# Decay sums turned channel-major, output product in three fp32r products, and a new order behind the value product

## Chip, cores and metric

The kernel runs on one core of a Trainium2 chip. The metric is device time in microseconds (us) of one execution; less is better. A traced execution gives the rows shown below. Matrix products run on TensorE (PE); VectorE (DVE), ScalarE (ACT) and GpSimd (POOL) do the elementwise work, SyncE (SP) issues most DMAs.

## What is computed

The input x has 8 sequences of 1024 tokens with 512 channels. First a residual step adds a projection of the normalised x and a smoothed patch embedding that depends on the lengths; then a gated linear attention with 8 heads of 64 follows, with a dense branch and a branch routed over 4 experts. Cut to what matters:

```python
x = x + depool(ctx, lens) + rmsnorm(layernorm(x)) @ W_in.T + b_in
h = layernorm(x)
q1, k1, v = h @ Wq, h @ Wk, h @ Wv
q2, k2 = h @ Wqa @ Wqb, softmax(h @ Wka @ Wkb)
gk1, gk2 = log_sigmoid(h @ Wg1a @ Wg1b + bg1) / 16, log_sigmoid(h @ Wg2a @ Wg2b + bg2) / 16
# per head, in chunks of 64 tokens; once dense, once for each expert with fac / mask
g = cumsum(gk); qg = q * exp(g); kg = k * exp(-g)
o = tril(qg @ kg.T) @ v + qg @ S
S = S * exp(g_last) + (k * exp(g_last - g)).T @ v
o = o * rsqrt(mean(o * o) + eps) * norm_w * silu(h @ Wga @ Wgb)
x = x + o @ Wo
```

## The kernel before

The 8192 tokens are 64 tiles of 128 tokens (a tile holds two chunks of 64). The program is written by hand with one instruction stream per engine and semaphores between them (`at(engine, semaphore, tile)` waits until a tile has reached a point). All five streams run the same `step(i, u)`: in one step, tile a = i goes through the first part (normalise x, smooth the patches, W_in product, new x), tile b = i - 1 through the projections and gates, and tile c = i - 2 through attention, state and output product. Four steps are written out, the middle runs in a loop of two steps, two steps drain. Each engine takes its stream strictly in order, so the order of the source lines is the schedule.

A prologue centres the weights and splits most of them into a high and a low fp32r part; `times` (L689) then makes a product of three fp32r products. The output weights `wo_s` stay fp32 (L1007 scales them).

The PE order of one step: attention of routed keys (L707), low products (L692 to L694 with `low_hi`), transpose of `xs` (L680), boundary products (L773, L774), which need VectorE's `tri_bound` (L1034), dense attention (L707), low transposes (L782), Wq, gates, Wk, up products, `own` (L713), `dense` (L720), `routed(0)` (L728), running sum 1 (L820: the fixed triangular matrix is the loaded operand and gate_l streams, tokens stay in the partitions), `routed(1)`, running sum 2 (L826), Wv, depool (L843), `kv` of routed keys (L850), W_in, `kvd` of dense keys (L862), small end-of-chunk sums (L867, L869), transposes of o_n, of the decayed queries and keys (L680), half of the output product (L894), transpose of the new x, the other half (L901).

VectorE multiplies the queries by the exponentials of the sums (L1186, L1190) and makes `kt2` (L1231), GpSimd makes `kt1` (L448) and `e2m` (L452), all token-major; ScalarE copies the turned results out of PSUM (L615 to L622) and takes the exponentials (L576 to L582, L605, L608). At the end of VectorE's step stand the new x (L1243), its statistics (L1246 to L1254), `dec_first` (L1258), `xn_lo` (L1263), the residual sum (L1268), and in the next step `tri_bound` (L1034). GpSimd ends its step with `rs2` (L461) and the product of the whole state with `dec` (L465). `v_e` (L594) on ScalarE waits for `kv` of the tile ahead, since kv reads the old `v_e`.

## Time and profile before

| | us |
|---|---|
| time, median of 3 runs | 2476.96 (2476.94 to 2478.38) |
| the profiled execution | 2478.13 |
| span of its instructions | 2476.0 |
| PE busy in it | 2398.0 (97%) |
| VectorE busy | 1953.2 (79%) |
| ScalarE busy | 1214.5 (49%) |
| GpSimd busy | 1079.2 (44%) |

The mean granted clock of TensorE is 0.99 of full speed. The chain of waits that ended last is 96% PE. Busy time is a share of the span; which wait ends last is read per step, from the rows below. In the timelines a PE product in fp32 is two instructions, and neighbouring instructions overlap by 0.05 to 0.2 us.

### The profile page before, as it was taken

What the parts mean: (1) busy time and instruction counts of PE and PEld (TensorE: products, weight loads), DVE (VectorE), ACT (ScalarE), POOL (GpSimd) and SP (SyncE); (2) the same over time, 40 slices, a digit from 0 to 9 for tenths busy, and PEclk for the clock granted to TensorE, in tenths of its full rate; (3) what the DMA queues carried; (4) which work ended last, traced back from release to release, by engine and by line L of the source; (5) the groups of instructions that cost most, each with busy time, mean ns of one, the idle gap of its engine ahead of it and who ended that gap; (6) DMA issues with size and microseconds to landing.
All of it is one profiled execution on the core that took longest, in us unless ns stands there. A gap on an engine that the chain in (4) does not pass through costs nothing.

```text
span 2476.0 us, 47861 instructions
## 1 busy us (share of the span) xinstructions
PE 2398.0 (97%) x16047; PEld 1728.3 (70%) x16047; DVE 1953.2 (79%) x4332; ACT 1214.5 (49%) x2387; POOL 1079.2 (44%) x804
## 2 busy tenths in 40 slices
PE   3599999999999999999999999999999999999997
PEld 2377777777777777777777777777777777777775
DVE  6687787787787787787788788778778778778775
ACT  2254555555455455455455455455455545545542
POOL 1235435444444444444443543543544444444452
PEclk9799999999999999999999999999999999999998
DMA  4223223323323323322322322322322332332320
GB/s 130 26 38 44 26 38 42 25 38 42 30 35 42 32 33 41 42 23 40 42 24 39 42 25 39 42 25 38 42 25 38 42 28 36 42 31 34 41 17 9
DMA packets 44976, 91.09 MB, mean 37 GB/s; under 512 B 9044, under 2 KB 9140, under 8 KB 44952
## 3 DMA queue, kind: packets, MB, share of 16 engines
q1 hardware_dynamic: 39904, 89.20, 28.7%
q10 hardware_dynamic: 5048, 1.59, 0.3%
q8 instruction: 13, 0.21, 0.0%
q14 instruction: 11, 0.09, 0.0%
HBM read 57.22 MB, written 16.78 MB: 30 GB/s over the span
## 4 chain that ended last, share of the span: by engine, by line
PE 96%; DVE 3%; POOL 0%; ACT 0%; issue 0%; SPq 0%; DMA 0%; DVEq 0%; POOLq 0%
PE pair_r L692 11%; PE pair_r L694 10%; PE pair_r L693 10%; PE pair_a L707 6%; PE pair_o L713 5%; PE pair_a L850 5%; PE pair_o L894 5%; PE pair_o L901 4%; PE pair_o L720 3%; PE pair_z L820 3%; PE pair_z L826 3%; PE pair_a L728 3%; PE pair_o L867 2%; PE pair_r L728 2%; PE pair_a L680 2%; PE pair_o L869 2%
## 5 line engine op out<-in xcount | busy, mean ns | idle before, releaser
L439 POOL TENSOR_TENSOR o<-o,g_silu 128x512 f32<-128x512 f32 x64 | 101.4, 1584 | 770.7 <-ACT o_n L586 770.7
L416 POOL TENSOR_TENSOR rs_a<-var_a,minus_half 128x2 f32<-128x2 f32 x64 | 45.0, 704 | 457.4 <-DVE var_a L1075 457.4
L594 ACT ACTIVATE v_e<-pair_r,onehot_rs 128x512 f32<-128x512 f32 x256 | 155.0, 689 | 128.8 <-PE pair_a L850 128.8
L1231 DVE SCALAR_TENSOR_TENSOR kt<-e2m,fac,k_rec 128x512 f32<-128x512 f32 x64 | 109.1, 1705 | 74.4 <-POOL e2m L452 74.4
L707 PEld LDWEIGHTS pair_a<-q_t,k_t 64*128 64x128 f32 x2048 | 124.3, 187 | 53.4 <-issue 49.4
L707 PE MATMUL pair_a<-q_t,k_t 64*128 64x128 f32 x2048 | 148.7, 285 | 1.9 <-DVE pair_a L1038 1.4
L465 POOL TENSOR_TENSOR state<-state,dec 128x1280 f32<-128x1280 f32 x64 | 149.0, 2328 | 2.4 <-DVE state L1236 2.4
L421 POOL TENSOR_TENSOR state<-state,dec_first 128x1280 f32<-128x1280 f32 x64 | 149.4, 2334 | 0.3
L527 ACT CAST xhat_hi<-pair_o 128x512 fp32r<-128x512 f32 x64 | 37.4, 585 | 226.1 <-PE pair_o L680 226.1
L599 ACT COPY o_t<-pair_a 128x512 f32<-128x512 f32 x64 | 37.4, 585 | 224.2 <-PE pair_a L680 224.2
L1263 DVE TENSOR_TENSOR xn_lo<-pair_z,xn_hi 128x512 fp32r<-128x512 f32 x64 | 44.3, 692 | 125.0 <-ACT xn_hi L627 125.0
L713 PEld LDWEIGHTS pair_o<-v,att 128*128 128x128 f32 x1024 | 120.7, 194 | 25.2 <-issue 23.6
L713 PE MATMUL pair_o<-v,att 128*128 128x64 f32 x1024 | 129.6, 280 | 1.4 <-DVE att L1094 1.4
L850 PE MATMUL pair_a<-v_e,kt 128*64 128x256 f32 x1024 | 125.6, 388 | 3.3 <-DVE o L1182 3.3
L692 PE MATMUL pair_r<-wv_hi,xn_hi 128*128 128x512 f32 x256 | 126.7, 495 | 0.0
L1147 DVE SCALAR_TENSOR_TENSOR gate_l<-gate_l,pair_z 128x1024 f32<-128x1024 f32 x64 | 78.1, 1221 | 60.0 <-ACT gate_l L557 60.0
L850 PEld LDWEIGHTS pair_a<-v_e,kt 128*64 128x64 f32 x1024 | 68.1, 137 | 79.4 <-issue 47.9
L894 PE MATMUL pair_o<-wo_s,o_t 128*128 128x512 f32 x256 | 121.9, 599 | 0.7 <-ACT o_t L599 0.7
L901 PE MATMUL pair_o<-wo_s,o_t 128*128 128x512 f32 x256 | 120.4, 593 | 0.0
L452 POOL TENSOR_TENSOR e2m<-k_exp,e2m 128x512 f32<-128x512 f32 x64 | 111.7, 1745 | 0.0
L692 PE MATMUL pair_r<-wq_hi,xn_hi 128*128 128x512 f32 x256 | 111.4, 435 | 0.0
L692 PE MATMUL pair_r<-w_in_hi,xhat_hi 128*128 128x512 f32 x256 | 109.3, 427 | 0.0
(370 smaller groups left out, 7535.1 us busy)
## 6 DMA issues: line engine op xcount, KB each, us to landing
ctx<-in_ctx SPq DMA_DIRECT2D x64, 512.0 KB, 3.6
xs<-in_x SPq DMA_DIRECT2D x64, 256.0 KB, 3.7
depool_last<-depool SPq DMA_DIRECT2D x64, 256.0 KB, 11.1
out<-x_late SPq DMA_DIRECT2D x64, 256.0 KB, 2.0
ctx<-in_L_xattn_W_in SPq DMA_DIRECT2D x1, 1024.0 KB, 6.6
wo_s<-in_L_ffn_Wo SPq DMA_DIRECT2D x4, 256.0 KB, 9.2
q<-in_L_ffn_Wq SPq DMA_DIRECT2D x2, 256.0 KB, 10.6
b_in_s<-in_L_xattn_b_in ACTq DMA_DIRECT2D x1, 256.0 KB
```

Of the source, the lines that this page charges most:

```text
L421: g.tensor_tensor(state[:, :, :, :], state[:, :, :, :], dec_first[:, pc, :, :].unsqueeze(3).to_broadcast([P, PAIRS, SLOTS, DK]), ALU.mult) ...
L465: g.tensor_tensor(state[:, :, :, :], state[:, :, :, :], dec[:, pc, 1, :, :].unsqueeze(3).to_broadcast([P, PAIRS, SLOTS, DK]), ALU.mult).th ...
L594: last = sc.mul(v_e[:, e, :], bank[3][:, :], onehot_rs[:, e:e + 1])
L692: mm(dst, x_hi[:, k, :], w_hi[:, k, :], start=(k == 0), stop=False)
L693: mm(dst, x_hi[:, k, :], w_lo[:, k, :], start=False, stop=False)
L694: return mm(dst, x_lo[:, k, :], w_hi[:, k, :], start=False, stop=(k == KC - 1))
L707: last = mm(pair_a[:, j, pr * P:(pr + 1) * P], kt[rows(j), pr, :], qt[rows(j), pr, :], start=first and pr == 0, stop=not first, skip_group ...
L713: mm(pair_o[:, j, pr * DK:(pr + 1) * DK], att1[:, j, pr, :], v[:, pc, head_cols(pr, j)], start=(pr == 0), stop=False, skip_group_check=True)
L728: last = mm(pair[:, j, :].rearrange("p (e a d) -> p a e d", e=NE, a=2)[:, pr % 2], q2_t[rows(j), pr, :], state[rows(j), pr, 1:SLOTS, :], s ...
L850: last = mm(bank[bk][rows(j), which * NE * DK:(which + 1) * NE * DK], kt2[:, hd], v_e[:, :, hd], start=True, stop=True)
L894: mm(bank[2][:, :], o_t[:, k, :], wo_s[:, k, :], start=(k == 0), stop=False)
L901: last = mm(bank[2][:, :], o_t[:, k, :], wo_s[:, k, :], start=False, stop=(k == KC - 1))
```

## The change

It has three parts. One: the running sums are made channel-major. gate_l becomes the loaded operand and the triangular matrix streams: four products of 128 columns for the dense gates, four of 136 for the routed ones, whose last 8 columns are the end-of-chunk sums per expert; the dense ones come from column 63 of the same sums. The small products (L867, L869) go. Queries and keys are transposed first, without decay, and VectorE multiplies them by the exponentials on the way out of PSUM; the keys that the state products need token-major are transposed back (8 transposes, `kt_turned`), and ScalarE copies them (`kt`). Two: Wo is split in high and low, the output product is 12 fp32r products; ScalarE makes the high part of the turned output and VectorE the low part (`o_t_made`). Three: W_in stands right behind the value product, depool, kv and kvd behind both; the transpose of xs and the boundary products stand ahead of the low products.

```diff
@@ gpsimd, prologue
+            pool.wait_ge(s["weights_in"], 16 * WEIGHTS)
+            for k in range(KC):
+                g.tensor_scalar(wo_rows[k], wo_rows[k], norm_col[:, 0:1], 0.0, ALU.mult, ALU.add).then_inc(s["wo_scaled"], 1)
+            for k in range(KC):
+                pool.wait_ge(s["wo_rounded"], k + 1)
+                g.tensor_tensor(wo_lo[:, k, :], wo_rows[k], wo_hi[:, k, :].bitcast(F32), ALU.subtract).then_inc(s["wo_split"], 1)
@@ gpsimd, step
-                    g.tensor_tensor(kt1[:, pb, :], k1[:, :], e1m[:, :], ALU.mult).then_inc(s["kt1_made"], 1)
...
-                    g.tensor_tensor(e2m[:, :], k2_exp[:, :], e2m[:, :], ALU.mult).then_inc(s["k2d_made"], 1)
+                    at(pool, s["k2_faced"], b)
+                    g.tensor_tensor(heads(k2_exp[:, :]), heads(k2_exp[:, :]), over_heads(k2_fac[:, :]),
+                                    ALU.mult).then_inc(s["k2s_made"], 1)
@@ scalar, step
+                if live(c):
+                    at(act, s["kt_turned"], c)
+                    at(act, s["kvd_made"], c - 1)
+                    sc.copy(kt[:, :, :], pair_z[:, :, :]).then_inc(s["kt_made"], 1)
...
+                    at(act, s["gt3_made"], b)
...
+                    for n in range(2):
+                        sc.activation(e2[:, n, 3, :], bank[6][:, 0:P], ACT.Exp, scale=1.0 - 2.0 * n)
+                    sc.activation(dv[:, 3, :, 1:SLOTS], bank[6][:, P:P + 2 * NE].rearrange("p (j e) -> p j e", j=2),
+                                  ACT.Exp).then_inc(s["gt3_exped"], 1)
...
                     at(act, s["o_turned"], c)
-                    at(act, s["y_made"], c - 1)
-                    sc.copy(o_t[:, :, :], bank[6][:, :].rearrange("p (c t) -> p c t", c=KC)).then_inc(s["o_t_made"], 1)
...
-                    sc.copy(q1_t[:, :, :], bank[3][:, :].rearrange("p (a t) -> p a t", a=PAIRS)).then_inc(s["q1_t_made"], 1)
...
+                    at(act, s["w_made"], a)
+                    sc.copy(o_t_hi[:, :, :], bank[6][:, :].rearrange("p (c t) -> p c t", c=KC)).then_inc(s["o_hi_made"], 1)
@@ tensor, step
+                if live(a):
+                    moved(pe, x_in, a, pa)
+                    at(pe, s["dep_copied"], a - 1)
+                    turn(4, xs[:, pa]).then_inc(s["xhat_turned"], 1)
+                    at(pe, s["tri_made"], a)
+                    mm(bank[3][:, 0:P], ones_b[:, :], tri_bound[:, :], start=True, stop=True)
...
                         last = times(bank[2][:, 0:2 * P + NE], xn_hi, xn_lo, low_hi, low_lo, k)
...
+                    turn(0, k1)
+                    turn(1, k2_t[:, :, :].rearrange("p a t -> p (a t)")).then_inc(s["kt_turned"], 1)
...
                     at(pe, s["l_made"], b)
-                    mm(bank[0][:, :], cum_mat[:, :], gate_l[:, 0, :], start=True, stop=True).then_inc(s["gt1_made"], 1)
+                    at(pe, s["q2_copied"], b)
+                    mm(bank[6][:, 0:P + 2 * NE], gate_l[:, 1, 3 * P:4 * P], cum_mat2[:, :], start=True, stop=True).then_inc(s["gt3_made"], 1)
+                    for k in range(3):
+                        last = mm(bank[1][:, k * (P + 2 * NE):(k + 1) * (P + 2 * NE)], gate_l[:, 1, k * P:(k + 1) * P],
+                                  cum_mat2[:, :], start=True, stop=True)
+                    last.then_inc(s["gt2_made"], 1)
+                    for k in range(KC):
+                        last = mm(bank[0][:, k * P:(k + 1) * P], gate_l[:, 0, k * P:(k + 1) * P], cum_mat1[:, :],
+                                  start=True, stop=True)
+                    last.then_inc(s["gt1_made"], 1)
                 if live(c):
...
+                    at(pe, s["gt3_exped"], c + 1)
                     routed(1, pair_a).then_inc(s["o_made"], 1)
...
+                if live(a):
+                    at(pe, s["xhat_lo_made"], a)
+                    for k in range(KC):
+                        last = times(bank[7][:, :], xhat_hi, xhat_lo, w_in_hi, w_in_lo, k)
+                    last.then_inc(s["w_made"], 1)
...
                     at(pe, s["o_n_made"], c)
                     at(pe, s["kv0_added"], c)
                     turn(6, o_n).then_inc(s["o_turned"], 1)
                 if live(b):
-                    turn(3, e1p).then_inc(s["q1_turned"], 1)
...
+                    turn(5, q2).then_inc(s["q2_turned"], 1)
+                    at(pe, s["k2s_made"], b)
+                    at(pe, s["gt1_exped"], b)
+                    turn(0, k2_exp).then_inc(s["k2_turned"], 1)
                     at(pe, s["v_copied"], b)
+                    turn(3, q1).then_inc(s["q1_turned"], 1)
...
+                    turn(4, k1).then_inc(s["k1_turned"], 1)
                 if live(c):
                     at(pe, s["o_t_made"], c)
+                    for k in range(KC):
+                        last = times(bank[2][:, :], o_t_hi, o_t_lo, wo_hi, wo_lo, k)
+                    last.then_inc(s["y_made"], 1)
                 if live(a):
                     at(pe, s["x1_made"], a)
                     at(pe, s["gt2_exped"], a - 1)
                     turn(1, x1).then_inc(s["xn_turned"], 1)
@@ vector
-            then(ve.tensor_scalar(wo_s[:, :, :], wo_s[:, :, :], norm_col[:, 0:1], None, ALU.mult))
...
-                    ve.tensor_tensor(e1p[:, :], q1[:, :], e1p[:, :], ALU.mult).then_inc(s["qt1_made"], 1)
...
-                    ve.tensor_tensor(e2p[:, :], q2[:, :], e2p[:, :], ALU.mult).then_inc(s["qt2_made"], 1)
...
+                    ve.tensor_scalar(k2_fac[:, :], k2_rec[:, :], fac[:, 0:1], None, ALU.mult).then_inc(s["k2_faced"], 1)
...
+                if live(c):
+                    at(dve, s["o_hi_made"], c)
+                    ve.tensor_tensor(o_t_lo[:, :, :], bank[6][:, :].rearrange("p (c t) -> p c t", c=KC),
+                                     o_t_hi[:, :, :].bitcast(F32), ALU.subtract).then_inc(s["o_t_made"], 1)
...
+                    decayed(q2_t[:, :, :], 5, e2, 0, s["q2_t_made"])
...
+                    decayed(k2_t[:, :, :], 0, e2, 1, s["k2_t_made"])
                 if live(a):
                     at(dve, s["w_made"], a)
...
                     ve.tensor_scalar(var2[:, :], mv2[:, 1:2], LN_EPS, None, ALU.add).then_inc(s["x1_var"], 1)
                 if live(b):
+                    at(dve, s["q1_turned"], b)
                     at(dve, s["dec_exped"], b)
+                    at(dve, s["o_base_made"], b - 1)
+                    decayed(q1_t[:, :, :], 3, e1, 0, s["q1_t_made"])
+                    at(dve, s["k1_turned"], b)
+                    decayed(k1_t, 4, e1, 1, s["k1_t_made"])
                     at(dve, s["state_first"], b - 2)
                     ve.tensor_scalar(dec_first[:, pb, :, :], dec[:, pb, 0, :, :], keep[:, bass.ds(b, 1)], None,
                                      ALU.mult).then_inc(s["dec_kept"], 1)
```

`decayed(dst, bk, e, n, made)` is one VectorE product of a PSUM bank with one of the two exponentials (`e1` dense, `e2` routed).

## Rows read from the trace of the kernel before

**Rows 1.** Stretch of one tile: length, busy us by engine, granted clock, DMA share, GB/s.

```profile
1199.90:1236.70 36.80, 36.80 (x250) 26.58 (x249) 29.61 (x67) 18.82 (x37) 16.72 (x13) 1.00 0.29 35
```

**Rows 2.** Chain of waits through one step: start us, us on the chain, what.

```profile
1210.14 1.05 PE pair_z L820 x2
...
1212.27 1.05 PE pair_z L826 x2
...
1213.78 0.23 PE pair_r L694
...
1218.85 0.43 PE pair_r L692
...
1221.82 0.61 PE pair_o L862 x16
1222.43 0.31 PE pair_o L867 x2
...
1224.31 0.49 PE pair_a L680 x4
1224.80 0.44 PE pair_r L680 x4
...
1226.55 1.72 PE pair_o L894 x4
...
1228.70 1.72 PE pair_o L901 x4
...
1231.52 0.32 PE pair_o L692
...
1246.96 1.05 PE pair_z L820 x2
```

**Rows 3.** Timeline of VectorE, same step: start us, us, operation, [idle before <-releaser].

```profile
1216.99 0.53 DVE L1198 TENSOR_SCALAR o_var<-o_ss 128x8 f32<-128x8 f32 x1
...
1219.58 0.68 DVE L1219 TENSOR_TENSOR state<-state,pair_a 128x512 f32<-128x512 f32 x1
1220.17 0.89 DVE L1225 TENSOR_TENSOR o_n<-o,o_rs 128x512 f32<-128x512 f32 x1
...
1225.20 0.75 DVE L1243 SCALAR_TENSOR_TENSOR x<-pair_r,rs_a,resid 128x512 f32<-128x512 f32 x1 [0.89 <-issue]
...
1226.94 0.15 DVE L1254 TENSOR_SCALAR var<-mv 128x1 f32<-128x1 f32 x1
1227.12 0.24 DVE L1258 TENSOR_SCALAR dec_first<-dec,keep 128x20 f32<-128x20 f32 x1
...
1231.07 0.24 DVE L1034 TENSOR_SCALAR tri_bound<-triu_b,bound 128x128 bf16<-128x128 bf16 x1
```

**Rows 4.** Timeline of ScalarE, same step.

```profile
1218.90 2.42 ACT L594 ACTIVATE v_e<-pair_r,onehot_rs 128x512 f32<-128x512 f32 x4 [2.06 <-PE pair_a L850]
1224.84 0.58 ACT L599 COPY o_t<-pair_a 128x512 f32<-128x512 f32 x1 [3.52 <-PE pair_a L680]
```

**Rows 5.** Timeline of GpSimd, same step.

```profile
1215.89 1.59 POOL L439 TENSOR_TENSOR o<-o,g_silu 128x512 f32<-128x512 f32 x1 [11.80 <-ACT o_n L586]
1217.59 1.64 POOL L441 TENSOR_TENSOR o_rs<-o_var,minus_half 128x8 f32<-128x8 f32 x1
...
1222.17 1.26 POOL L456 TENSOR_TENSOR resid<-depool,g_init_s 128x512 f32<-128x512 f32 x1
...
1227.75 2.33 POOL L465 TENSOR_TENSOR state<-state,dec 128x1280 f32<-128x1280 f32 x1
```

**Rows 6.** All instructions of one VectorE line: ns min/median/max.

```profile
L1129 DVE TENSOR_SCALAR decay_w<-dist x64: 216/219/490, 89.1 to 2383.4; 128x128 f32<-128x128 f32 x64
```

**Rows 7.** Timeline of PE at tile 0, then stretches as in Rows 1.

```profile
112.94 1.13 PE L820 MATMUL pair_z<-gate_l,cum_mat 128*128 128x512 f32 x2 [2.02 <-DVE gate_l L1147]
...
112.00:125.00 13.00, 12.06 (x66) 9.58 (x66) 8.16 (x14) 8.34 (x20) 6.49 (x4) 1.00 0.29 10
...
2438.00:2441.00 3.00, 2.69 (x13) 2.72 (x14) 0.36 (x2) 1.19 (x3) 2.57 (x2) 0.50 0.00 0
```

More of the change, by code:

```diff
@@ L40 @@
 B_COEF = math.exp(LOGP)
-WEIGHTS = 5 + 3 * KC
+WEIGHTS = 9 + 3 * KC
 SELECTED = 10
@@ L119, in xattn_ffn @@
         xhat_lo = sb("xhat_lo", [P, KC, P], F32R)
+        o_t_hi, o_t_lo = xhat_hi, xhat_lo
         tri_bound = sb("tri_bound", [P, P], BF16)
@@ L193, in xattn_ffn @@
         w_z_rows = gate_l
-        scratch = [v[:, n, :].rearrange("p (c n) -> p c n", n=P) for n in range(2)] + [q2_t[:, :, :], kt2[:, :].rearrange("p (c n) -> p c n", n=P)]
+        scratch = [v[:, n, :].rearrange("p (c n) -> p c n", n=P) for n in range(2)] + [q2_t[:, :, :], k2_t[:, :, :]]
         lens_i = lens_rows[0:NCOL, :]
@@ L204, in xattn_ffn @@
         hi_no = scratch[1][:, 3, 0:NCOL]
-        w_stage = [[sig, q2, q1, k1], [x1, e1p, e1m, e2p], [o, resid, q1_t[:, :, :].rearrange("p a t -> p (a t)"), k2_exp]]
-        w_low = kt1[:, :, :].rearrange("p a n -> p (a n)").rearrange("p (c n) -> p c n", c=KC)
+        e_rows = [e[:, n, :, :].rearrange("p a t -> p (a t)") for e, n in ((e1, 0), (e1, 1), (e2, 0))]
+        w_stage = [[sig, q2, q1, k1], [x1, *e_rows], [o, resid, q1_t[:, :, :].rearrange("p a t -> p (a t)"), k2_exp]]
+        wo_rows = [o_n[:, :], depool[:, :], e2[:, 1, :, :].rearrange("p a t -> p (a t)"), xs[:, 1, :]]
+        w_low = kt[:, :, :].rearrange("p a n -> p (a n)").rearrange("p (c n) -> p c n", c=KC)
         w_in_rows = ctx[:, :, :].rearrange("p a n -> p (a n)").rearrange("p (c n) -> p c n", c=KC)
@@ new lines, in step @@
+                    for j in range(2):
+                        last = sc.activation(dv[:, 0:3, j, 1:SLOTS], sums2[:, :, P + NE * j:P + NE * (j + 1)], ACT.Exp)
+                    last.then_inc(s["gt2_exped"], 1)
+                    at(act, s["gt1_made"], b)
+                    at(act, s["k1_t_made"], b - 1)
+                    for n in range(2):
+                        last = sc.activation(e1[:, n, :, :], bank[0][:, :].rearrange("p (a t) -> p a t", a=PAIRS), ACT.Exp,
+                                             scale=1.0 - 2.0 * n)
@@ L681, in turn @@
                 return last
-            def product(bk, lhs_t, w):
-                for k in range(KC):
-                    last = mm(bank[bk][:, :], lhs_t[:, k, :], w[:, k, :], start=(k == 0), stop=(k == KC - 1))
-                return last
             def times(dst, x_hi, x_lo, w_hi, w_lo, k):
@@ L756, in step @@
                     attention(k2_t, q2_t, True).then_inc(s["a2_made"], 1)
-                if live(b):
-                    at(pe, s["xn_lo_made"], b)
-                    at(pe, s["res_made"], b - 2)
-                    for k in range(KC):
-                        last = times(bank[2][:, 0:2 * P + NE], xn_hi, xn_lo, low_hi, low_lo, k)
-                    last.then_inc(s["low_made"], 1)
                 if live(c):
@@ L774, in step @@
                     mm(bank[3][:, P:P + 1], tri_bound[:, :], ones_b[:, 0:1], start=True, stop=True).then_inc(s["cum_made"], 1)
+                if live(b):
+                    at(pe, s["xn_lo_made"], b)
+                    at(pe, s["res_made"], b - 2)
+                    for k in range(KC):
+                        last = times(bank[2][:, 0:2 * P + NE], xn_hi, xn_lo, low_hi, low_lo, k)
+                    last.then_inc(s["low_made"], 1)
                 if live(c):
+                    turn(0, k1)
+                    turn(1, k2_t[:, :, :].rearrange("p a t -> p (a t)")).then_inc(s["kt_turned"], 1)
                     at(pe, s["a2_masked"], c)
@@ L835, in step @@
                     at(pe, s["q1_copied"], b)
+                if live(a):
+                    at(pe, s["xhat_lo_made"], a)
+                    for k in range(KC):
+                        last = times(bank[7][:, :], xhat_hi, xhat_lo, w_in_hi, w_in_lo, k)
+                    last.then_inc(s["w_made"], 1)
                 if live(c):
@@ L849, in step @@
                                 hd = slice((2 * pr + j) * DK, (2 * pr + j + 1) * DK)
-                                last = mm(bank[bk][rows(j), which * NE * DK:(which + 1) * NE * DK], kt2[:, hd],
+                                last = mm(bank[bk][rows(j), which * NE * DK:(which + 1) * NE * DK], kt[:, 1, hd],
                                           v_e[:, :, hd], start=True, stop=True)
                         last.then_inc(made, 1)
-                if live(a):
-                    at(pe, s["xhat_lo_made"], a)
-                    for k in range(KC):
-                        last = times(bank[7][:, :], xhat_hi, xhat_lo, w_in_hi, w_in_lo, k)
-                    last.then_inc(s["w_made"], 1)
                 if live(c):
@@ L898, in step @@
                     turn(1, x1).then_inc(s["xn_turned"], 1)
-                if live(c):
-                    for k in range(2, KC):
-                        last = mm(bank[2][:, :], o_t[:, k, :], wo_s[:, k, :], start=False, stop=(k == KC - 1))
-                    last.then_inc(s["y_made"], 1)
             run(pe, step)
```

163 lines of the change are left out of this document (64 added, 99 removed).

## Prediction

> **What bounds the kernel now.** The stretch table of one tile comes first. In 36.80 us TensorE is busy for 36.80 us, VectorE for 29.61, ScalarE for 18.82 and GpSimd for 16.72 [rows 1]. TensorE (PE) bounds, and no other engine has to be faster. But this also means that a microsecond of PE work that goes is won only if no wait takes its place: the work that the change takes away or moves has been the cover of other engines' latencies. Next come the chain of waits, for the net length of each PE block [rows 2], and then VectorE, ScalarE and GpSimd in order of time through the same step [rows 3 to 5]. The first running sum comes back after 1246.96 - 1210.14 = 36.82 us [rows 2]: that is one step, 64 of them are 2356 us, and prologue, fill and drain are the rest. The sum is made against the profiled execution, 2478.13 us (span 2476.0 and 2.1 around it); the median of the runs is 2476.96, 0.05% less.
>
> **PE work removed, per tile.** Two running-sum products, 1.05 us each. The sixteen instructions of the small end-of-chunk sums, from 1222.43 to 1224.31: 1.88. The output product, 2 x 1.72: 3.44. And W_in no longer begins behind products of another array shape, where its first product takes 0.43 instead of 0.23: 0.20 [rows 2]. Together 7.62 us.
>
> **PE work added.** Eight more transposes at 0.44 for four: 0.88. The output product as 12 products of 0.23, with a little at its start: 2.85. The value product now follows routed(1), of another shape: 0.20 [rows 2]. The eight channel-major sums (136 and 128 columns, gate_l as the loaded operand, 16 instructions) are not in the trace. From below: the small sums load the same operand and stream 2 or 8 columns, 1.88 for 16. From above: four instructions of 512 columns take 1.72, 0.43 each, so 0.11 for 136 columns, and if nothing of load (0.12) and stream overlapped, 16 x 0.23 = 3.7. I take 1.9, by the row with the same load, and 0.2 for the change of shape: 2.1. Added together 6.03, net -1.6 us (from -1.8 to 0). Were that all, a step would take 35.2 us and the kernel 2478 - 64 x 1.6 = 2376 us.
>
> **Wait one: o_n.** Between kv and the transpose of o_n stand W_in and the small sums now; afterwards only kvd, 0.61 us. VectorE must still add kv1 to the state and then make o_n. Those two start 0.59 apart, and o_n takes 0.89 [rows 3]. Counted from the end of kv (call it K): the add starts at 0.04, o_n at 0.64, it is done at 1.55, while PE is ready at about 0.6. So 1.0 us of new PE idle time in each tile.
>
> **Wait two: tri_bound, and what stands ahead of it.** The transpose of xs and the boundary products are moved ahead of the low products. So they need tri_bound sooner, and with it all that precedes it in VectorE's order. From K: ScalarE makes v_e, 2.42, then the hi copy of the turned output, 0.58: done at 2.95 [rows 4]. Behind this copy VectorE's queue stands: o_t_lo, q2_t, k2_t at 0.60 (as the state add) to 4.78; from the start of x1 to the end of var 1226.94 + 0.15 - 1225.20 = 1.89, to 6.67 [rows 3]. Var releases rs2 and then the large state product on GpSimd. That starts 0.66 us after var's end and takes 2.33: from 7.33 to 9.66 [rows 5]. Now dec_first is issued right behind var, 0.03 us after its end [rows 3], ahead of the state product. In the change q1_t and k1_t (0.60 each) go first, so dec_first comes at 7.9, inside the state product.
>
> **What that costs.** VectorE's small operations from SBUF to SBUF don't run beside a GpSimd operation here. The 128x8 o_var takes 0.53 and ends at 1217.52 [rows 3], just as o times g_silu ends on GpSimd, 1217.48 [rows 5]. The 128x128 dist_p takes 0.22 in nearly all tiles and 0.49 at most [rows 6]. So dec_first would end at 9.75 instead of 8.1. Its price lies between nothing (if its form isn't held up) and 1.65 us; I take the upper end, as o_var is the same kind of operation at nearly its size.
>
> The Trainium skill, "SBUF — State Buffer", section "Who interferes with whom", speaks against this order as well: VectorE and GpSimd share one port pair, whichever starts first holds it for its whole instruction, and tensor_scalar asks for it in its two-port mode. By it dec_first is held and the sum is the one below; without it the sum is rival (c). The trace agrees for o_var, and no row shows dec_first itself held.
>
> **The sum.** Behind dec_first come xn_lo and the residual sum (0.60 each) and tri_bound (0.24) [rows 3]: from 9.65 to 11.1, and PE starts the boundary products at K + 11.2. From there to the next K all is PE work: 35.2 less what stands between K and that place. This is kvd 0.61, the transpose of xs 0.64 and the blocks from 1224.31 to 1231.52 with 2.85 in place of 3.44 [rows 2], 6.6; together 7.9. So 27.3, and the step is 11.2 + 27.3 = 38.5 us, 1.7 more than now. Wait one lies inside this loop (kv, v_e, hi copy, VectorE's tail, boundary products, PE, kv) and is not added again. About 62 steps have all three tiles in flight: +105 us. Prologue: the wo scaling leaves VectorE, and four GpSimd subtractions (at most 4 x 1.26 [rows 5]) can hold up VectorE's own: from 0 to 5, I take 3; fill and drain 2. 2478 + 105 + 5 = **2588 us**.
>
> Costed at nothing: ScalarE's copy of the turned keys (about 1 us) and its further exponentials, by 18 us of its idle time in a step [rows 1]; GpSimd's one key product in place of two; the wait of routed(1) for the third sum's exponentials, since three short operations run beside 1.7 us of further sums (were that cover gone, its lateness would add to the loop in full); kvd's wait for the depool copy, under kv.
>
> **Rivals.**
> (a) o_n is held too. Behind the o sums GpSimd has three 128x512 operations at 1.26 and o_rs at 1.64 [rows 5]; added up from the same place, the second resid add starts within 0.1 us of o_n. If it is first, o_n ends at K + 2.4, and the hi copy, which waits for its transpose, starts 0.75 later: 39.2 us a step, 2478 + 62 x 2.4 + 5 = **2632**.
> (b) TensorE's clock falls in the new idle time of some 2.3 us. For it: in the drain, behind waits, the granted clock is 0.50 (1.2 GHz) from 2438 to 2441. Against: behind 2.02 us of idle time at 112.94 it stays at 1.00 [rows 7]. Three us at 0.50 hold 1.5 us of work at 1.00, so 1.5 lost: in a third of the tiles **2619**, in all of them 2681.
> (c) dec_first isn't held. Then xn_lo starts at 8.05 and tri_bound at 9.25. If that one is held to 9.66, the step is 37.1 us: **2501**. If not, 36.85: 2485.
> (d) Faster: the saving outlives the waits. They must stay under 1.6 us a tile together. That holds if nothing is held and VectorE's queue is free when the x1 transpose ends: o_n in 0.68, as the add before it, leaves 0.8 of wait one; xn_hi, xn_lo, residual sum and tri_bound in a row (2.1) against attention and the xs transpose leave 0.6 of wait two. 35.2 + 1.4 = 36.6, or 36.4 with the cheap end of the sums: **2465**. Against it: VectorE's tail alone, unheld, asks for K + 9.5 (c).
>
> **Chances and range.** Forecast 0.58; (a) 0.13; (b) 0.10; (c) 0.10; (d) 0.07; 0.02 for gate sums near their dear end, above 2660. A measurement of this kernel tells about 0.2%, 5 us, from no change. Faster is (d): 0.07. Same is the unheld half of (c), 2485 give or take the errors of its terms: 0.05. Slower is the rest, 0.88. The range leaves out (d), that half and the far end of (b): 2490 to 2660.
>
> **What would show it.** In the profile after: dec_first at 1.9 us instead of 0.24, ending with the state product; PE idle for about 2.3 us a tile ahead of the boundary products, put down to VectorE, and for 1.0 us ahead of the o_n transpose; o_n at 0.7 to 0.9 (about 1.8 in case (a)); the eight sums near 2.1 us and the output product near 2.85; a granted clock of 1.0 through the loop (not so in case (b)). The forecast is wrong if dec_first stays short, or if PE's idle time stands elsewhere, above all at routed(1).

## The result, and the profile after

| | before | after |
|---|---|---|
| time, us, median of 4 runs | 2477.1 (2476.94 to 2478.38) | 2703.4 (2699.3 to 2710.0) |
| the profiled execution, us | 2478.13 | 2710.01 (span 2708.3) |
| PE busy, us | 2398.0 (97%) | 2386.0 (88%) |
| one step of the loop, us | 36.82 | 39.2 to 39.4 in 10 of 61 steps, 39.5 to 39.8 in 10, 40.7 to 41.0 in 41 |

The changed kernel takes 1.0915 times as long (95% interval 1.0892 to 1.0938). Forecast were 2588 us, with a range up to 2660: the side was right, the size was not. The step is measured here and below as the distance between the starts of two depool products on PE; the first two steps, in which the pipeline fills, are left out.

The first fence has stretches of the kernel after, with the columns of [rows 1]: three whole steps, one of each length (the middling one first), and then 6 us of the longest one.

```profile
767.28:807.09 39.81, 37.02 (x258) 29.51 (x257) 32.47 (x70) 18.18 (x38) 14.20 (x12) 0.96 0.27 33
807.09:846.40 39.31, 35.33 (x257) 27.84 (x256) 32.32 (x70) 18.13 (x38) 14.11 (x12) 1.00 0.27 33
1211.35:1252.21 40.86, 36.90 (x257) 29.24 (x256) 32.31 (x70) 18.12 (x38) 14.11 (x12) 0.96 0.27 32
1224.00:1227.00 3.00, 1.05 (x9) 1.05 (x10) 3.00 (x5) 0.48 (x1) 0.51 (x1) 0.95 0.06 25
1227.00:1230.00 3.00, 3.00 (x15) 2.78 (x14) 1.42 (x9) 0.00 (x0) 0.00 (x0) 0.50 0.76 246
```

In the short step PE works for 35.33 us, against 36.80 before, at a granted clock of 1.00, and stands still for 4.0. In the long step the same instructions take 36.90 us: behind a stretch in which PE was busy for 1.05 of 3 us, the granted clock is 0.50 (1.2 GHz) from 1227 to 1230. So two things are new, two waits of PE in every step, and a stretch at 1.2 GHz (a slow stretch) in 51 of the 61 steps. In 41 of them it stands behind the second wait, as here, and costs 1.5 to 1.6 us. In the ten middling steps it stands behind the first wait, ahead of the second; the second wait gets shorter by most of the loss, and the step is only 0.2 to 0.5 us longer than at full clock. The next rows, groups of instructions by line, say where the idle time is and what ended it.

```profile
L687 PE MATMUL pair_a<-ident,o_n 128*128 128x128 f32 x256 | 46.1, 308 | 122.1 <-DVE o_n L1220 122.1
L767 PE MATMUL pair_r<-tri_bound,ones_b 128*128 128x128 bf16 x64 | 14.8, 232 | 115.3 <-DVE tri_bound L1038 115.3
...
L1271 DVE TENSOR_SCALAR dec_first<-dec,keep 128x20 f32<-128x20 f32 x64 | 112.6, 1759 | 0.0
L1220 DVE TENSOR_TENSOR o_n<-o,o_rs 128x512 f32<-128x512 f32 x64 | 105.4, 1647 | 0.0
```

122.1 and 115.3 us in 64 tiles are 1.9 and 1.8 a tile, at the two places of the forecast. No other wait of PE comes back in the loop: what the prediction costed at nothing, the wait of routed(1) among it, ended none. Both VectorE instructions behind them are long: dec_first takes 1.76 us in the mean (0.24 in [rows 3]) and o_n 1.65 (0.89 there). The timelines of the long step show why: VectorE first, then GpSimd, then PE.

```profile
1211.52 0.23 DVE L1199 TENSOR_SCALAR k_fac<-k_rec,fac 128x8 f32<-128x8 f32 x1
...
1213.43 0.69 DVE L1210 TENSOR_TENSOR state<-state,pair_a 128x512 f32<-128x512 f32 x1 [0.18 <-PE pair_a L871]
...
1214.90 1.63 DVE L1220 TENSOR_TENSOR o_n<-o,o_rs 128x512 f32<-128x512 f32 x1
...
1217.89 0.69 DVE L1230 TENSOR_TENSOR xhat_lo<-pair_a,xhat_hi 128x512 fp32r<-128x512 f32 x1 [1.04 <-ACT xhat_hi L629]
...
1221.42 0.15 DVE L1262 TENSOR_SCALAR var<-mv 128x1 f32<-128x1 f32 x1
...
1222.73 1.81 DVE L1271 TENSOR_SCALAR dec_first<-dec,keep 128x20 f32<-128x20 f32 x1
1224.46 0.68 DVE L1276 TENSOR_TENSOR xn_lo<-pair_z,xn_hi 128x512 fp32r<-128x512 f32 x1
1225.06 0.67 DVE L1281 TENSOR_TENSOR x_late<-pair_o,x_late 128x512 f32<-128x512 f32 x1
1225.66 0.24 DVE L1038 TENSOR_SCALAR tri_bound<-triu_b,bound 128x128 bf16<-128x128 bf16 x1
```

```profile
1209.34 1.30 POOL L449 TENSOR_TENSOR o<-o,g_silu 128x512 f32<-128x512 f32 x1 [13.91 <-ACT o_n L616]
1210.74 1.64 POOL L451 TENSOR_TENSOR o_rs<-o_var,minus_half 128x8 f32<-128x8 f32 x1
1212.36 1.04 POOL L455 TENSOR_TENSOR k_exp<-k_exp,k_fac 128x512 f32<-128x512 f32 x1
1213.36 1.28 POOL L460 TENSOR_TENSOR resid<-depool,g_init_s 128x512 f32<-128x512 f32 x1
1214.71 1.26 POOL L463 TENSOR_TENSOR resid<-resid,xs 128x512 f32<-128x512 f32 x1
...
1222.18 2.33 POOL L469 TENSOR_TENSOR state<-state,dec 128x1280 f32<-128x1280 f32 x1
```

```profile
1216.58 0.66 PE L687 MATMUL pair_a<-ident,o_n 128*128 128x128 f32 x4 [1.87 <-DVE o_n L1220]
...
1218.74 0.48 PE L693 MATMUL pair_o<-wo_hi,xhat_hi 128*128 128x512 f32 x1
...
1221.58 0.60 PE L687 MATMUL pair_z<-ident,x 128*128 128x128 f32 x4
...
1225.95 0.23 PE L767 MATMUL pair_r<-tri_bound,ones_b 128*128 128x128 bf16 x1 [2.09 <-DVE tri_bound L1038]
...
1226.49 0.28 PE L693 MATMUL pair_o<-low_hi,xn_hi 128*128 128x260 f32 x1
...
1227.62 0.42 PE L693 MATMUL pair_o<-low_hi,xn_hi 128*128 128x260 f32 x1
...
1228.27 1.05 PE L687 MATMUL pair_z<-ident,k 128*128 128x128 f32 x4
```

dec_first (1222.73) starts inside the large state product and ends at 1224.54, with it (1222.18 + 2.33 = 1224.51). o_n (1214.90) starts 0.19 us behind GpSimd's second residual addition and ends 0.56 behind it. So o_n is late for its transpose by 1.87 us, and tri_bound for the boundary products by 2.09. Behind this the low products go from 0.28 to 0.42 us and four transposes from 0.60 to 1.05: the clock. In the middling step at 767.28 it is the four transposes behind the first wait that take 1.07, and the second wait is 0.84 us:

```profile
772.60 1.07 PE L687 MATMUL pair_a<-ident,o_n 128*128 128x128 f32 x4 [1.95 <-DVE o_n L1220]
...
782.39 0.23 PE L767 MATMUL pair_r<-tri_bound,ones_b 128*128 128x128 bf16 x1 [0.84 <-DVE tri_bound L1038]
```

### The profile page after: what moved, and what is told of

Its sections match the earlier page's. It is cut to its first block, busy times and chain, and to the rows that moved or that the text cites. A ratio compares the mean times of both kernels' runs of the same rounds, so it can differ in the third digit from the quotient of the medians.

```text
span 2708.3 us, 48717 instructions
## 1 busy us (share of the span) xinstructions
PE 2386.0 (88%) x16559; PEld 1888.2 (70%) x16559; DVE 2128.3 (79%) x4525; ACT 1175.5 (43%) x2455; POOL 926.7 (34%) x748
## 4 chain that ended last, share of the span: by engine, by line
PE 70%; DVE 17%; issue 10%; ACT 1%; DVEq 1%; POOL 1%; SPq 0%; DMA 0%; POOLq 0%
PE pair_r L693 9%; PE pair_r L694 9%; PE pair_r L695 9%; PE pair_o L714 5%; PE pair_a L871 4%; DVE o_n L1220 4%; PE pair_z L687 3%; PE pair_a L708 3%; PE pair_o L721 2%; PE pair_a L729 2%; PE pair_r L729 2%; PE pair_a L737 2%; PE pair_z L831 2%; PE pair_o L744 2%; PE pair_o L861 2%
## 5 line engine op out<-in xcount | busy, mean ns | idle before, releaser
L540 ACT COPY kt<-pair_z 128x1024 f32<-128x1024 f32 x64 | 64.8, 1012 | 319.8 <-PE pair_z L687 319.8
L634 ACT CAST xn_hi<-pair_z 128x512 fp32r<-128x512 f32 x64 | 37.5, 585 | 300.9 <-PE pair_z L687 300.9
L465 POOL TENSOR_TENSOR rs<-var,minus_half 128x1 f32<-128x1 f32 x64 | 35.7, 558 | 359.7 <-DVE var L1262 359.7
L687 PE MATMUL pair_a<-ident,o_n 128*128 128x128 f32 x256 | 46.1, 308 | 122.1 <-DVE o_n L1220 122.1
L687 PEld LDWEIGHTS pair_a<-ident,o_n 128*128 128x128 f32 x256 | 29.1, 149 | 131.0 <-DVE o_n L1220 131.0
L767 PE MATMUL pair_r<-tri_bound,ones_b 128*128 128x128 bf16 x64 | 14.8, 232 | 115.3 <-DVE tri_bound L1038 115.3
L1271 DVE TENSOR_SCALAR dec_first<-dec,keep 128x20 f32<-128x20 f32 x64 | 112.6, 1759 | 0.0
L616 ACT ACTIVATE o_n<-o 128x512 f32<-128x512 f32 x64 | 40.4, 632 | 161.6 <-DVE o L1183 161.6
L693 PE MATMUL pair_r<-wv_hi,xn_hi 128*128 128x512 f32 x256 | 107.9, 421 | 0.0
L693 PE MATMUL pair_o<-wo_hi,xhat_hi 128*128 128x512 f32 x256 | 106.6, 416 | 1.4 <-DVE xhat_lo L1230 1.4
L693 PE MATMUL pair_r<-wk_hi,xn_hi 128*128 128x512 f32 x256 | 107.6, 420 | 0.0
```

What stands on the lines that cost most here:

```text
L687: last = te.transpose(bank[bk][:, k * P:(k + 1) * P], src[:, k * P:(k + 1) * P], ident[:, :])
L693: mm(dst, x_hi[:, k, :], w_hi[:, k, :], start=(k == 0), stop=False)
L1271: ve.tensor_scalar(dec_first[:, pb, :, :], dec[:, pb, 0, :, :], keep[:, bass.ds(b, 1)], None, ALU.mult).then_inc(s["dec_kept"], 1)
```

## Experiments

The theory (T) is that three terms add up in each step: dec_first held by the state product, o_n held by the second residual addition, and the clock. Rivals stand with each run. A step "at full clock" is the median of the steps without a slow stretch, 39.26 us for the change; how many of the 61 steps had one is told beside it.

**1. dec_first ahead of q1_t and k1_t.**

```diff
@@ vector, behind var
+                    at(dve, s["dec_exped"], b)
+                    at(dve, s["state_first"], b - 2)
+                    ve.tensor_scalar(dec_first[:, pb, :, :], dec[:, pb, 0, :, :], keep[:, bass.ds(b, 1)], None,
+                                     ALU.mult).then_inc(s["dec_kept"], 1)
                     at(dve, s["q1_turned"], b)
...
                     decayed(k1_t, 4, e1, 1, s["k1_t_made"])
-                    at(dve, s["state_first"], b - 2)
-                    ve.tensor_scalar(dec_first[:, pb, :, :], dec[:, pb, 0, :, :], keep[:, bass.ds(b, 1)], None,
-                                     ALU.mult).then_inc(s["dec_kept"], 1)
```

> The change with one edit: VectorE makes dec_first right behind var, ahead of q1_t and k1_t, as in the kernel before. Theory T (three terms add up in each step of the changed kernel, 40.87 us: dec_first held by the large state product, o_n held by the second residual addition, and a granted clock at 1.2 GHz behind the wait for tri_bound): dec_first falls from 1.81 to 0.24 us, the wait of the boundary products from 2.1 to about 1.0 us, 1.3 us a step less; if the clock then stays at 1.00, 1.6 more: 2525 us, or 2622 if the clock still falls. Rival R (tri_bound is late for another reason, VectorE's queue itself): dec_first gets short and the time stays within 15 us of 2703.

Measured: 2568.0 us (1.0357 times before, 1.034 to 1.0375). Step 37.95 at full clock, 39.4 in 11 steps. Groups by line:

```profile
L1266 DVE TENSOR_SCALAR dec_first<-dec,keep 128x20 f32<-128x20 f32 x64 | 15.4, 241 | 1.9
L1038 DVE TENSOR_SCALAR tri_bound<-triu_b,bound 128x128 bf16<-128x128 bf16 x64 | 25.9, 405 | 0.0
...
L767 PE MATMUL pair_r<-tri_bound,ones_b 128*128 128x128 bf16 x64 | 14.8, 232 | 42.0 <-DVE tri_bound L1038 42.0
```

The same operation, two instructions (1.2 us) earlier in VectorE's queue, takes 0.24 us. The step at full clock falls by 39.26 - 37.95 = 1.31 us and PE's wait from 1.8 to 0.7 us a tile. Now tri_bound runs into the state product and takes 0.41 instead of 0.24. The clock stays up in more steps, but not in all: the result lies between the two times of T. Rival R falls.

**2. The second residual addition behind o_n.**

```diff
                     at(pool, s["xb_made"], a)
+                    if live(c):
+                        at(pool, s["o_n_made"], c)
                     g.tensor_tensor(resid[:, :], resid[:, :], xs[:, pa, :], ALU.add).then_inc(s["resid_made"], 1)
```

> The change with one edit: GpSimd's second residual addition waits for o_n. Theory T: o_n falls from 1.7 to 0.7 to 0.9 us, the wait of its transpose from 1.9 to about 1.0, and the step by up to 0.75: 2657 us, with the clock falling as before. Rival: the hi copy of the turned output has slack behind v_e or the addition delays x by as much, and the time stays within 15 us of 2703.

Measured: 2647.2 us (1.0686, 1.0668 to 1.0704). Step 38.62 at full clock, 40.1 in 34 steps.

```profile
L1222 DVE TENSOR_TENSOR o_n<-o,o_rs 128x512 f32<-128x512 f32 x64 | 44.2, 691 | 0.0
...
L689 PE MATMUL pair_a<-ident,o_n 128*128 128x128 f32 x256 | 42.2, 287 | 60.8 <-DVE o_n L1222 60.8
```

o_n without company takes 0.69 us, and the step is 39.26 - 38.62 = 0.64 shorter. o_n not held and dec_first held is the case that was forecast, and the wait left, 0.95 us a tile (60.8 in 64), is the forecast's 1.0.

**3. The wait for tri_bound filled with work.** The transpose of xs is done five times into the same place.

```diff
+                    for _ in range(4):
+                        turn(4, xs[:, pa])
                     turn(4, xs[:, pa]).then_inc(s["xhat_turned"], 1)
```

> The change with one edit: the transpose of xs is done five times over instead of once, into the same place, so that TensorE works through the wait for tri_bound (4 x 0.44 us more of work in a wait of 2.1). Theory T: the granted clock stays at 1.00 through the step, the low products and key transposes run at full speed, and the step falls by about 1.6 us although there is more work: 2604 us. Rival: the clock falls for a reason other than this idle time (or the slow instructions are slow for another reason): 2703 or more.

Measured: 2656.4 us (1.0731, 1.0711 to 1.0752). The kernel has 1.76 us more PE work a tile and is 47 us faster than without it. Two whole steps, as in the first fence:

```profile
838.91:878.22 39.31, 37.09 (x274) 29.58 (x272) 32.33 (x70) 18.19 (x38) 14.11 (x12) 1.00 0.28 33
1193.59:1234.07 40.48, 38.52 (x274) 31.08 (x273) 32.49 (x70) 18.13 (x38) 14.20 (x12) 0.96 0.27 32
```

The slow stretch is left in 6 steps instead of 51. There the clock is low behind the other wait, that for o_n, which was not filled (PE's timeline):

```profile
1198.91 0.66 PE L687 MATMUL pair_a<-ident,o_n 128*128 128x128 f32 x4 [1.96 <-DVE o_n L1222]
...
1200.46 1.06 PE L687 MATMUL pair_r<-ident,q 128*128 128x128 f32 x4
```

At full clock the step is what it was, 39.3: the filling itself costs nothing. The expectation of 2604 took a loss of 1.6 us in 62 steps for granted; it is that large in 41 only, and 6 slow steps of 40.5 us are left, so the gain had to be smaller. That idle time brings the slow stretch about is shown; the rival falls.

**4. W_in back between kv and kvd.**

```diff
@@ tensor, behind the value product
-                if live(a):
-                    at(pe, s["xhat_lo_made"], a)
-                    for k in range(KC):
-                        last = times(bank[7][:, :], xhat_hi, xhat_lo, w_in_hi, w_in_lo, k)
-                    last.then_inc(s["w_made"], 1)
@@ tensor, behind kv
+                if live(a):
+                    at(pe, s["xhat_lo_made"], a)
+                    for k in range(KC):
+                        last = times(bank[7][:, :], xhat_hi, xhat_lo, w_in_hi, w_in_lo, k)
+                    last.then_inc(s["w_made"], 1)
```

> The change with one edit: the W_in product stands again between the state products kv and kvd, as before. Theory T: the wait of the o_n transpose goes (W_in's 2.8 us cover o_n even held at 1.7), kv comes 2.8 us sooner, but x waits for W_in and the tail of VectorE behind it is as long as it was: 38.0 us a step, and 1.6 more where the clock falls, 2555 to 2655 us. Rival (the place of W_in is the whole loss): the saving in PE work shows, 2380 to 2400 us.

Measured: 2565.5 us (1.0361, 1.0344 to 1.0379). Step 37.90 at full clock, 39.5 in 13. A whole step, as in the first fence, and the group of the wait that is left:

```profile
1109.27:1147.17 37.90, 35.81 (x258) 27.55 (x257) 32.17 (x69) 18.17 (x39) 14.44 (x11) 1.00 0.29 35
```

```profile
L767 PE MATMUL pair_r<-tri_bound,ones_b 128*128 128x128 bf16 x64 | 14.8, 231 | 129.0 <-DVE tri_bound L1038 129.0
```

The wait for o_n is gone, though o_n still takes 1.6 us: W_in covers it. The wait for tri_bound is no shorter, 2.0 us a tile. PE's own work is 35.81 instead of 35.33, so W_in's place behind the value product saves 0.5 us, but the cover that W_in gave o_n was worth 1.9. The place of W_in is a part of the loss and not the whole.

**5 and 6. Pairs of edits.** Experiment 5 has the edits of 1 and 2, experiment 6 those of 1 and 4.

> The change with both edits at once: dec_first right behind var, and the second residual addition behind o_n. Theory T (terms add up): each edit was worth 1.3 and 0.7 us in steps at full clock (39.3 to 38.0 and to 38.6), so together 37.3 us a step; the waits left are about 0.9 and 0.7 us, and the clock should stay at 1.00 in nearly all steps, since idle time was longer in all runs in which it fell: 2477 + 62 x 0.5 + 5 = 2513 us, 12 more if it still falls in as many steps as with dec_first alone. Rival (o_n and dec_first hide behind each other): no better than dec_first alone, 2568.

> The change with dec_first right behind var and W_in again between kv and kvd. Theory T: with W_in back the step at full clock was 37.95, and dec_first early takes another 1.3 off: 36.6 us a step and 2470 us, some 10 to 20 more if the clock still falls in some steps. Rival (PE work was not cut by 1.6 us, the loop is now PE's own work at the old length): the period stops at 36.8 with hardly any PE idle time left, 2480.

Measured: experiment 5 2514.9 us (1.0157, 1.014 to 1.0174), step 37.21; experiment 6 2464.0 us (0.9949, 0.9932 to 0.9966), step 36.61; in the loop of neither there is a slow stretch. dec_first is worth 1.31 us alone, 38.62 - 37.21 = 1.41 with edit 2 and 37.90 - 36.61 = 1.29 with edit 4. The terms add up to within 0.1 us, and with the waits down to 0.9 and 0.7 us the clock term is gone. Experiment 6 keeps all of parts one and two and is 0.5% faster than the kernel before; PE is busy for 35.84 us of its step, so its rival falls too.

**7. A first order without waits, and how it failed.** W_in as in 4, the transpose of x1 ahead of the output product, and on VectorE x, its variance and dec_first ahead of the state addition and o_t_lo.

```diff
@@ vector, behind o_n
+                    ve.scalar_tensor_tensor(x1[:, :], bank[7][:, :], rs_a[:, 0:1], resid[:, :], ALU.mult,
+                                            ALU.add).then_inc(s["x1_made"], 1)
...
+                    ve.tensor_scalar(var2[:, :], mv2[:, 1:2], LN_EPS, None, ALU.add).then_inc(s["x1_var"], 1)
...
+                    at(dve, s["state_first"], b - 2)
+                    ve.tensor_scalar(dec_first[:, pb, :, :], dec[:, pb, 0, :, :], keep[:, bass.ds(b, 1)], None,
+                                     ALU.mult).then_inc(s["dec_kept"], 1)
                 if live(c):
                     at(dve, s["kvd_made"], c)
...
@@ tensor, behind the q and k transposes
+                    turn(1, x1).then_inc(s["xn_turned"], 1)
                 if live(c):
                     at(pe, s["o_t_made"], c)
```

> Parts one and two of the change with another order: W_in between kv and kvd, the transpose of x1 ahead of the output product, and on VectorE x, its variance and dec_first ahead of the state addition and o_t_lo. Theory T: no wait of over 0.3 us is left on PE, so the step is PE's own work, 35.2 to 35.6 us: 2385 to 2415 us, and the clock stays at 1.00. Rival (the channel-major sums and the fp32r product save less than was summed): no PE idle time and a step above 36, over 2430.

Measured: 2525.8 us (1.0198, 1.0181 to 1.0215), step 37.58. The expectation is missed by one wait:

```profile
L687 PE MATMUL pair_o<-ident,k 128*128 128x128 f32 x256 | 41.9, 286 | 107.4 <-DVE state L1247 107.4
```

The transpose of k writes over the bank in which kvd lies, so it waits for the state addition, and that now stood behind x, which waits for the residual. 1.73 us a step are the price of one small addition queued behind a waiting instruction: the mistake of the change once more. The idle time of 1.73 us left the clock at 1.00 in all 61 steps.

**8. W_in's place alone, in the kernel before.** Its product is moved behind the value product, and nothing else.

```diff
                     at(pe, s["q1_copied"], b)
+                if live(a):
+                    at(pe, s["xhat_lo_made"], a)
+                    for k in range(KC):
+                        last = times(bank[7][:, :], xhat_hi, xhat_lo, w_in_hi, w_in_lo, k)
+                    last.then_inc(s["w_made"], 1)
```

> The kernel before with one part of the change alone: the W_in product right behind the value product, depool and state products behind both; sums, output product and the order of the low products as before. Theory T: with the end-of-chunk sums still between kv and the o_n transpose (2.5 us with kvd) o_n is covered, the low products still stand ahead of the boundary products, and nothing of VectorE's order changes: 36.8 to 37.1 us a step, 2465 to 2495. Rival (the named order is the loss by itself): over 2550.

Measured: 2531.4 us (1.0225, 1.0207 to 1.0242), step 37.37, 38.8 in 8 steps. Both expectations are missed. The cover of the end-of-chunk sums is enough for o_n, but not for the state addition, on which the transpose of kt1 waits. VectorE's timeline of one step, and the transpose on PE:

```profile
1213.84 1.28 DVE L1225 TENSOR_TENSOR o_n<-o,o_rs 128x512 f32<-128x512 f32 x1
1215.04 1.76 DVE L1231 SCALAR_TENSOR_TENSOR kt<-e2m,fac,k_rec 128x512 f32<-128x512 f32 x1
1216.72 0.41 DVE L1236 TENSOR_TENSOR state<-state,pair_o 128x256 f32<-128x256 f32 x1
```

```profile
1217.23 0.63 PE L680 MATMUL pair_o<-ident,kt 128*128 128x128 f32 x4 [0.77 <-issue]
```

The addition stands behind o_n and the long product for kt2, and it ends 0.1 us ahead of the transpose. The profile names no releaser here; what else this transpose waits for, kt1 and the depool copy, was done by 1212.2. So W_in's new place alone, in the kernel before, costs 54 us.

**9. The order reworked.** As in 7, but on VectorE the order is: o_n, state addition, x, o_t_lo, mean and variance of x1, dec_first, q2_t, k2_t, xn_lo, residual sum, q1_t, k1_t. On PE the low products also stand ahead of the transpose of xs again. q1_t and k1_t come last, since attention needs them last.

```diff
@@ vector, behind the state addition
+                    ve.scalar_tensor_tensor(x1[:, :], bank[7][:, :], rs_a[:, 0:1], resid[:, :], ALU.mult,
+                                            ALU.add).then_inc(s["x1_made"], 1)
                 if live(c):
                     at(dve, s["o_hi_made"], c)
...
+                    ve.tensor_scalar(var2[:, :], mv2[:, 1:2], LN_EPS, None, ALU.add).then_inc(s["x1_var"], 1)
...
+                    at(dve, s["state_first"], b - 2)
+                    ve.tensor_scalar(dec_first[:, pb, :, :], dec[:, pb, 0, :, :], keep[:, bass.ds(b, 1)], None,
+                                     ALU.mult).then_inc(s["dec_kept"], 1)
...
@@ vector, behind the residual sum
+                    decayed(q1_t[:, :, :], 3, e1, 0, s["q1_t_made"])
...
+                    decayed(k1_t, 4, e1, 1, s["k1_t_made"])
```

> Parts one and two of the change with an order of their own. PE: W_in between kv and kvd, the transpose of x1 ahead of the output product, the low products ahead of the transpose of xs. VectorE: state addition, x, o_t_lo, mean and variance of x1, dec_first, q2_t, k2_t, xn_lo, residual sum, q1_t, k1_t. The kernel of the run before this one with the same aim lost 1.73 us a step at the k transpose, which waited for the state addition queued behind x; without that wait its step is 35.85 us. Theory T: no PE wait of over 0.3 us, 35.9 us a step, 2415 to 2430 us, clock at 1.00. Rival (VectorE's queue is late in any order): a wait of 0.5 us or more in its place, over 2450.

Measured: 2407.4 us (0.9714, 0.9697 to 0.973), step 35.63 throughout, with no slow stretch. T is met in its waits, and the time lies 8 us below its range, since the step was expected at 35.9. A whole step, and VectorE's two groups:

```profile
1008.06:1043.69 35.63, 35.63 (x257) 27.55 (x256) 30.53 (x69) 18.14 (x39) 14.51 (x11) 1.00 0.30 37
```

```profile
L1220 DVE TENSOR_TENSOR o_n<-o,o_rs 128x512 f32<-128x512 f32 x64 | 103.9, 1624 | 0.0
L1254 DVE TENSOR_SCALAR dec_first<-dec,keep 128x20 f32<-128x20 f32 x64 | 16.0, 249 | 1.9
```

PE is busy for 35.63 of 35.63 us. o_n is still held, 1.62 us, but it lies beside W_in and costs nothing. Parts one and two are worth 2.9% where the order lets them through; how much of it is each one's was not run apart. The prologue's part is small: 62 x (36.82 - 35.63) = 74 us would make 2404.

**10 and 11. PE's order against VectorE's.** Experiment 10 is the change with PE's whole order as before (W_in between kv and kvd, low products first, the transpose of x1 between the halves of the output product) and VectorE's order untouched. Experiment 11 is the change with the low products first, and nothing else. What is new in the diff is the move of the low products, which both have:

```diff
@@ tensor, ahead of the transpose of xs
+                if live(b):
+                    at(pe, s["xn_lo_made"], b)
+                    at(pe, s["res_made"], b - 2)
+                    for k in range(KC):
+                        last = times(bank[2][:, 0:2 * P + NE], xn_hi, xn_lo, low_hi, low_lo, k)
+                    last.then_inc(s["low_made"], 1)
...
                     turn(4, xs[:, pa]).then_inc(s["xhat_turned"], 1)
```

And the halves of the output product in experiment 10:

```diff
-                    for k in range(KC):
+                    for k in range(2):
+                        times(bank[2][:, :], o_t_hi, o_t_lo, wo_hi, wo_lo, k)
...
+                    turn(1, x1).then_inc(s["xn_turned"], 1)
...
+                    for k in range(2, KC):
                         last = times(bank[2][:, :], o_t_hi, o_t_lo, wo_hi, wo_lo, k)
```

> The change with TensorE's whole order as before: W_in between kv and kvd, the low products ahead of the transpose of xs, the transpose of x1 between the halves of the output product. VectorE's order stays that of the change, dec_first behind q1_t and k1_t. Theory T: dec_first is still held by the state product, and what waits for VectorE's tail is now the low products (xn_lo and the residual sum stand just behind dec_first): near 37.9 us a step at full clock, 2550 to 2575 with the clock falling in some steps. Rival (the loss is TensorE's order): 2480 or less.

> The change with one edit: the low products stand again ahead of the transpose of xs and the boundary products. Theory T: what waits is then the low products, for xn_lo and the residual sum, which stand right behind the held dec_first and 0.24 us ahead of tri_bound, so the wait moves and does not shrink: 39.3 to 39.9 us a step at full clock, 2690 to 2750 with the clock falling. Rival (the moved boundary products are the loss): the wait goes, 38.0 us a step or less, under 2610.

Measured: experiment 10 2613.1 us (1.0549, 1.0531 to 1.0567), step 38.28 at full clock and 39.9 in 25 steps; experiment 11 2741.9 us (1.1067, 1.1048 to 1.1085), steps of 41.0 with a slow stretch in nearly all (60). In both the wait moves to the low products, 2.25 and 2.6 us a step, put down to the residual sum behind dec_first; the group in experiment 10:

```profile
L693 PE MATMUL pair_o<-low_hi,xn_hi 128*128 128x260 f32 x256 | 79.2, 309 | 142.5 <-DVE x_late L1284 139.8 <-DVE xn_lo L1279 2.7
```

So with PE's whole order as before the loss is still 136 us, and what is late is VectorE's tail. Experiment 10 misses its range by 38 us: the step was expected at 37.9, 0.4 too low, and there are 25 slow steps where "some" were expected.

## Why the prediction was wrong in size

**PE's work: right.** Forecast 35.2 us a step, measured 35.33 at full clock. The channel-major sums, for which [rows 2] had only neighbours, were taken at 2.1 with the change of shape; in PE's timeline, from the first of them to the routed products behind, they take 1204.57 - 1202.56 = 2.01.

```profile
1202.56 0.50 PE L825 MATMUL pair_a<-cum_mat,gate_l 128*128 128x136 f32 x2
1202.89 0.86 PE L827 MATMUL pair_z<-cum_mat,gate_l 128*128 128x136 f32 x6
1203.59 1.05 PE L831 MATMUL pair_z<-cum_mat,gate_l 128*128 128x128 f32 x8
1204.57 0.70 PE L729 MATMUL pair_a<-state,q_t 64*128 64x256 f32 x4
```

The output product was taken at 2.85; from its start at 1218.74 to the transpose of x1 at 1221.58 are 2.84. The saving by W_in's place was taken as 0.20 and is 0.5 (experiment 4). That the total agrees so well is in part luck: these two terms alone would make it 0.4 us less, and blocks that the sum left at their old length used that up, above all the transposes of x1 and xs, 0.53 us (from 817.33) and 0.66 (from 818.95) instead of 0.44 each.

**Wait two: right.** dec_first was forecast at 1.9 us and the wait at 2.3; they are 1.81 and 2.09 in the long step shown, 1.76 and 1.8 in the mean. Without the held o_n the step is 38.62 (experiment 2), and 38.5 was forecast for just that case. That it was dec_first is shown by experiment 1, that PE's order alone was not the cause by experiments 10 and 11. The prediction's sentence that VectorE's small operations from SBUF to SBUF don't run beside a GpSimd operation is too wide, though: k_fac, a small VectorE operation from SBUF to SBUF, takes 0.23 us at 1211.52 beside GpSimd's o_rs (1210.74 to 1212.38). For dec_first beside the state product it held.

**Wait one: the first failed step.** It was taken as 1.0 us, since o_n was taken as 0.89; it is 1.9, since o_n takes 1.63. Rival (a) named this, and put the second residual addition "within 0.1 us of o_n". Its sum for GpSimd, three operations at 1.26 and o_rs at 1.64, 5.42 us in all, was good: in the change 1214.71 - 1209.34 = 5.37 us lie between the start of o times g_silu and that addition (the key product takes 1.04 instead of 1.26, the rest a little more). It made a tie of the two starts, and the tie was called the wrong way: the addition starts 0.10 to 0.19 us ahead of o_n in all 62 tiles that have both. Between two alternatives 0.1 us apart, 0.58 against 0.13 was far too sure. The price of (a) was right: a step of 39.2 forecast, 39.26 measured.

**The clock: the second failed step.** Rival (b) had a chance of 0.10, because the clock stays at 1.00 behind 2.02 us of idle time at tile 0 [rows 7]. That was one wait, alone, in one tile. In the kernel after, waits of 1.9 and 2.1 us stand 9 us apart in most steps, and the clock falls in 51 of 61. The price was right where the slow stretch stands behind the last wait of the step: 1.5 us forecast, 1.6 measured in the 41 long steps and 1.4 to 1.6 in experiments 1, 2, 4, 8 and 10. It is 1.2 in experiment 3 and at most 0.5 in the ten steps where a wait follows that takes it up.

**The sum: the third failed step.** The forecast, (a) and (b) were set up as alternatives, each with a chance and a time, and the range as what holds most of them. They exclude each other in nothing: a held o_n makes more idle time, and more idle time makes the clock fall. By the prediction's own prices, (a) at 2632 and 1.5 us in 41 steps make 2694, and 2703.4 was measured. The case of both was not in the list, and the range ended at 2660.

**Prologue, fill and drain: too small.** They were put at 5 us and are 14: the third depool product starts at 162.9 us instead of 148.2, and from the start of the last one to the end are 80.9 us instead of 81.8. In experiment 4 these are 151.9 and 77.3, no more than before in sum. So this too is W_in's place, in the first tiles, and not the splitting of Wo, which the prediction charged. With these 9 us more the sum is 2703.

**Rivals (c) and (d)** had their condition refuted: dec_first is held. But experiment 9 shows that (d)'s 2465 set the possible gain too low: its two remaining waits were taken as given, and an order of the queues takes them away.

**What stays open.** Which steps get the slow stretch. Idle time brings it about (experiment 3), but its length alone doesn't tell: one wait of 1.73 us in each step left the clock at 1.00 in experiment 7, while one of 0.77 us in experiment 8, behind the sixteen instructions that stream 2 or 8 columns, was followed by a slow stretch in 8 steps.

## What to carry to other kernels

When PE is full, an edit that shortens or moves its work gives away cover: list for every moved block what it was hiding, and put into VectorE's queue in the order of need what the next PE block waits for, with no instruction ahead of it that itself waits. Small operations on VectorE should stand where GpSimd is idle, or ahead of its long operations; here 1.2 us of queue position made a 0.24 us operation a 1.8 us one. Rivals that can all be true at once are terms of a sum, and the range must reach to that sum.

## What the runs showed of the hardware

**How VectorE is held.** o_n has both operands in SBUF and takes 0.69 us alone and 1.63 when GpSimd's addition starts 0.19 us before it. The state addition of the same size, with one operand in PSUM, takes 0.69 at 1213.43, inside GpSimd's residual product (1213.36 to 1214.64). The Trainium skill, "SBUF — State Buffer", section "Who interferes with whom", says that a VectorE instruction with two SBUF inputs contends with a GpSimd instruction that reads SBUF, and one with at most one SBUF input outside the two-port modes does not. The trace agrees in both cases. tensor_scalar on 20 elements a partition, dec_first, is held as long as the GpSimd instruction lasts: 1.81 us for 0.24 us of work. The kernel before had such a case too: kt2, all from SBUF, starts 0.07 us behind GpSimd's residual product (1222.17 in [rows 5]) and takes 1.74 us, and 0.75 in its shortest tile.

```profile
1222.24 1.74 DVE L1231 SCALAR_TENSOR_TENSOR kt<-e2m,fac,k_rec 128x512 f32<-128x512 f32 x1 [1.18 <-POOL e2m L452]
```

Not every GpSimd instruction holds: k_fac, a tensor_scalar on 8 elements a partition, takes 0.23 us in all 64 tiles, though it stands beside o_rs, a power of 8 elements a partition that takes 1.64. No run tells why.

**The clock falls without a long stop.** In the kernel after no PE wait in the loop is longer than 2.1 us, and yet the granted clock is 0.50 for about 3 us in 51 of 61 steps. The Trainium skill, "TensorE: Matmul & The Clock Gate", section "A second HAM failure mode: psum-queue depth-cycling", describes a kernel whose clock swings because PE stands still briefly and often; the rows of this case agree (0.50 from 1227 to 1230, behind 2.09 us of idle time).

**Filling can pay.** 1.76 us of useless transposes in a wait made the kernel 47 us faster (2703.4 to 2656.4), by keeping the clock at 1.00 in 55 of 61 steps.
